# One scatter per pair of experts into two halves, and part of attention's opening moved between the experts' products

**Profile.** The page is one execution under the profiler, slowest core; times in us unless marked ns, Lnnn a source line. Parts: engine busy times, 40 slices in busy tenths (PEclk is TensorE's granted clock), DMA queues, the critical chain, the costliest instruction groups (busy, mean ns, idle before and its releaser), DMA issues. The chain is left out here.

```text
span 3430.3 us, 35343 instructions
## 1 busy us (share of the span) xinstructions
PE 2825.5 (82%) x9605; PEld 1295.8 (38%) x9606; DVE 1462.6 (43%) x2651; ACT 753.9 (22%) x1153; POOL 1194.3 (35%) x851
## 2 busy tenths in 40 slices
PE   5876864899999476278898996883899999999998
PEld 2332321644444233033333334331444444444454
DVE  6999998501110111256656544411232333223332
ACT  4534542200000000023333342000111111111111
POOL 4555655011101011106454430365233333333333
PEclk8988989699999788589999997896899999999999
DMA  4222222110000997405176001244666655665644
GB/s 160 73 64 66 68 61 73 76 46 10 12 12 2 338 337 232 136 0 137 32 197 169 1 1 38 101 168 171 200 140 141 141 122 109 171 162 129 139 88 72
DMA packets 268647, 377.17 MB, mean 110 GB/s; under 512 B 50322, under 2 KB 166355, under 8 KB 268562
## 3 DMA queue, kind: packets, MB, share of 16 engines
q1 hardware_dynamic: 210962, 241.92, 22.0%
q0 software_dynamic: 57600, 134.17, 17.3%
HBM read 232.66 MB, written 160.27 MB: 115 GB/s over the span
## 5 line engine op out<-in xcount | busy, mean ns | idle before, releaser
L1451 PE MATMUL e_psg<-e_wgu,e_xsT 128*128 x1280 | 591.0, 605 | 29.1 <-SPq L1297 16.1
L1330 POOL DMA_INDIRECT out_x<-e_yo,e_dest x160 | 254.9, 1593 | 646.1 <-DMA out_x<-e_yo,e_dest 483.7
L541 PE MATMUL ps_y<-hc,ident 128*128 128x512 f32 x512 | 271.0, 664 | 149.8 <-POOL hc L263 149.2
L263 POOL TENSOR_TENSOR hc<-hs,bcst 128x1024 f32<-128x1024 f32 x128 | 300.5, 2348 | 233.8 <-DVE ps_b L438 233.8
L730 POOL DMA_INDIRECT slots_in<-r_xn,scat x192 | 187.5, 977 | 474.9 <-DVE r_xn L836 415.6
L1451 PEld LDWEIGHTS e_psg<-e_wgu,e_xsT 128*128 128x128 f32 x1280 | 232.0, 191 | 273.1 <-issue 271.7
L1467 PE MATMUL e_pso<-e_wd,e_hT 128*128 x640 | 300.8, 592 | 0.7 <-DVE e_hT L1395 0.7
L1400 DVE TENSOR_TENSOR e_h<-e_psg,e_sg 128x256 f32<-128x256 f32 x160 | 67.9, 425 | 544.5 <-ACT e_sg L1360 544.5
L444 DVE TENSOR_TENSOR_SCAN hs<-dA,ps_b 128x1024 f32<-128x1024 f32 x128 | 292.6, 2286 | 15.0 <-ACT dA L361 10.7
L971 PE MATMUL r_ps_g<-r_xnT,r_wg 128*128 (+1 forms) x480 | 225.8, 615 | 22.7 <-ACT r_sg L761 22.7
L971 PE MATMUL r_ps_u<-r_xnT,r_wu 128*128 (+1 forms) x480 | 217.6, 596 | 5.1 <-issue 4.4
(11 more groups left out here) (329 smaller groups left out, 3522.4 us busy)
## 6 DMA issues: line engine op xcount, KB each, us to landing
e_xs<-slots_in POOLq DMA_DIRECT2D x160, 272.0 KB
slots_in<-zeros SPq DMA_DIRECT2D x160, 256.0 KB, 2.3
bcst<-bc_rows SPq DMA_DIRECT2D x128, 256.0 KB, 4.1
e_wd<-in_wd SPq DMA_DIRECT2D x64, 512.0 KB
e_wg<-in_wg SPq DMA_DIRECT2D x16, 1408.0 KB
e_wu<-in_wu SPq DMA_DIRECT2D x16, 1408.0 KB
e_wgu<-in_wg SPq DMA_DIRECT2D x32, 512.0 KB
e_wgu<-in_wu SPq DMA_DIRECT2D x32, 512.0 KB
```

What stands on the lines that cost most here:

```text
L263: pool.tensor_tensor(hc[:, it % 2, half(h), :], hs[:, it % 2, half(h), :], bc(bcst[:, q, 1, :], 1, HB), ALU.mult).then_inc(sem["hc"], 1)
L541: i = pe.matmul(ps_y[:, t, :], c["ident"][:, :], hc[:, it % 2, t, :], start=False, stop=False, skip_group_check=True)
L1330: pool.indirect_dma_start(out[:, :], bass.IndirectOffsetOnAxis(dest[:, q, 0:1], 0), yo[:, q, :], None, bounds_check=T + P - 1, oob_is_err= ...
L1451: j = pe.matmul(ps_g[:, q % 2, :], xsT[:, q % 2, k, :], wgu[:, bass.ds(e % RING, 1), k, :], start=k == 0, stop=k == KH - 1)
```

**Starting point.**

| what | us |
|---|---|
| time, median of 3 runs | 3425.91 (3424.25 to 3433.65) |
| the profiled execution's own time | 3431.84 |
| span of its trace | 3430.3 |
| TensorE busy over the span | 2825.5 (82%) |
| `expert_stage0`: first fetch issued | 1119.67 |
| `expert_stage0`: the last tile's transposes begin | 1344.79 |
| `expert_stage0`: the last scatter is issued | 1412.17 |
| attention: first load issued | 1420.56 |
| attention: first scores | 1516.40 |

**Task.**

```python
# layer 0, experts: 2048 tokens of 512, E=32 experts, K=4 per token, capacity 64
topw, topi = jax.lax.top_k(probs, K)
pos = (jnp.cumsum(oh, axis=0) * oh).sum(-1) - 1            # place of a token within its expert
xe = jnp.zeros((E, CAP, h)).at[sel, posc].add(x[tok] * valid[:, None])
g = silu(jnp.einsum('ech,ehf->ecf', xe, Wg))               # f = 352
u = jnp.einsum('ech,ehf->ecf', xe, Wu)
ye = jnp.einsum('ecf,efh->ech', g * u, Wd)
out = shared.at[tok].add(ye[sel, posc] * (w * valid)[:, None])
x = x + out
# layer 1, attention: 16 heads of 32, keys from y (ctx_1024) alone, queries from x
q = _ln((layernorm(x) @ Wq + bq).reshape(b, s1, H, HD), qn_w, qn_b)
k = _ln((y_main @ Wk + bk).reshape(b, s2, H, HD), kn_w, kn_b)
k_dca = _ln((y_dca @ Wk_dca + bk_dca).reshape(b, 16, H, HD), kn_dca_w, kn_dca_b)
ctx = _attn(q, k, v) + _attn(q, k_dca, v_dca)
x = x + ctx @ Wo + bo
```

**Modification.** Three things are changed together.

- The residual in DRAM gets a second half of the same size, filled with zeros by GpSimd at the start of the kernel. The first expert of a tile adds into the first half, the second into the second, so one scatter serves both. Attention loads both halves and sums them: batch 0 with a VectorE addition, batches 1 to 3 with DMAs that accumulate.
- The parts of attention's opening that need no residual (the centring of its weights, the keys of batch 0, the keys and values of the 16 extra positions, the masks) move into `expert_stage0`, between the tiles, where they use the memory of x, which is stored in DRAM at that time. Two PSUM banks go to them.
- The ring of tiles has three slots instead of four, the PSUM tiles of the gate and up products one buffer instead of two, and the loops over tiles are unrolled.

```diff
 def mamba_stage(nc, pl0, c, I, D, x):
+                with pool.Fori(0, (T + P) // P) as i:
+                    pool.dma_start(D["x0"][bass.ds(T + P + i * P, P), :].rearrange("p (c z) -> p c z", z=P),
+                                   bc(c["zeros"][:, :], 1, H // P)).then_inc(sem["zfill"], 16)
...
-def expert_stage0(nc, c, I, D):
+def expert_stage0(nc, c, I, D, x, A):
-        RING = 4
+    RING = 3
...
-                def fetch(t, q):
-                    sp.dma_start(xs[:, q, :], D["xs0"][bass.ds(t * P, P), :]).then_inc(landed[q], 16)
...
-                        hold(sp, sem["down"], 1 + i * RING + q - RING + 1, c["held"])
-                        hold(sp, sem["dest"], 1 + i * RING + q - RING + 1, c["held"])
-                        fetch(i * RING + q, q)
+                def fetch(t):
+                    q = t % RING
+                    if t >= RING:
+                        sp.wait_ge(sem["down"], t - RING + 1)
+                        sp.wait_ge(sem["dest"], t - RING + 1)
+                    sp.dma_start(xs[:, q, :], D["xs0"][t * P:(t + 1) * P, :]).then_inc(landed_in[q], 16)
...
+                fetch(0)
+                fetch(1)
+                sp.dma_start(wk[:, :, :], I["wkv"][:, 0:H].rearrange(tiled, p=P)).then_inc(sem["kin"], 16)
+                sp.dma_start(bk[:, :], I["bkv"][:, 0:H].to_broadcast([P, H])).then_inc(sem["kin"], 16)
+                sp.dma_start(ctxT, I["ctxT"][:, 0:S].rearrange(tiled, p=P)).then_inc(sem["kin"], 16)
+                fetch(2)
...
+                fetch(3)
+                sp.dma_start(wq[:, :, :], I["wq"].rearrange(tiled, p=P)).then_inc(sem["qin"], 16)
+                sp.dma_start(bq[:, :], I["bq"].to_broadcast([P, H])).then_inc(sem["qin"], 16)
+                for t in range(4, TILES):
+                    fetch(t)
...
-                    for z in range(2):
-                        if not (first and z == 0):
-                            hold(pool, sem["out"], 16 * (2 * t + z), c["held"])
...
-                        pool.indirect_dma_start(D["x0"][:, :], bass.IndirectOffsetOnAxis(dest[:, q, z:z + 1], 0), yo[:, q, :], None,
-                                                bounds_check=T + P - 1, oob_is_err=False, compute_op=ALU.add)\
-                            .then_inc(sem["out"], 16)
+                def add(t):
+                    pool.wait_ge(sem["yo"], t + 1)
+                    if t > 0:
+                        pool.wait_ge(sem["out"], 16 * t)
+                    pool.indirect_dma_start(D["x0"][:, :], bass.IndirectOffsetOnAxis(dest[:, t % RING, 0:1], 0), yo[:, t % RING, :],
+                                            None, bounds_check=2 * (T + P) - 1, oob_is_err=True, compute_op=ALU.add)\
+                        .then_inc(sem["out"], 16)
...
+                turn_rows(0)
+                for t in range(TILES):
+                    if t + 1 < TILES:
+                        turn_rows(t + 1)
+                    if t > 0:
+                        turn_hidden(t - 1)
+                    up(t)
+                    if t > 0:
+                        down(t - 1)
+                    if 3 <= t < 7:
+                        key(t - 3)
+                    if t == 7:
+                        dca_key()
+                    if 4 <= t < 8:
+                        turn_head("K", t - 4)
+                    if t == 8:
+                        turn_head("KD", 0)
+                        dca_value(0)
+                    if t == 9:
+                        dca_value(1)
+                turn_hidden(TILES - 1)
+                down(TILES - 1)
...
 def attention_stage
-        xn = sb("xn", [P, H])
-        xnT = sb("xnT", [P, KH, P])
+        xn = sb("xn", [P, 2, H])
+        xnT = sb("xnT", [P, 2, KH, P])
...
+                row_in(0)
+                sp.dma_start(acc[:, :, :], D["x0"][T + P:T + P + S, :].rearrange("(t p) h -> p t h", p=P)).then_inc(sem["xhalf"], 16)
...
+                for b in range(1, B):
+                    pool.wait_ge(xin[b], 16)
+                    rows = D["x0"][T + P + b * S:T + P + (b + 1) * S, :].rearrange("(t p) h -> p t h", p=P)
+                    pool.dma_start(x[:, b * TB:(b + 1) * TB, :], rows, accum_op=ALU.add).then_inc(xsum[b], 16)
...
-                key(0, 0)
-                key(0, 1)
-                turn_head("K", 0, 0)
...
-                dca_key()
...
-                dca_value(0)
-                dca_value(1)
                 turn_x(0, 0)
+                turn_x(0, 1)
                 query(0, 0)
-                turn_x(0, 1)
                 query(0, 1)
+                turn_x(0, 2)
                 turn_head("Q", 0, 0)
-                turn_x(0, 2)
                 query(0, 2)
+                turn_x(0, 3)
                 turn_head("Q", 0, 1)
-                turn_x(0, 3)
                 query(0, 3)
```

More of the change, by code:

```diff
@@ L1002, in _, with attention_tiles @@
                     down(b)
-def expert_stage0(nc, c, I, D):
-    FR = F0 - 2 * P
+def attention_tiles(pl):
+    a = {}
+    sb = lambda n, shape, dt=F32: a.__setitem__(n, pl.sb("a_" + n, shape, dt))
+    sb("wk", [P, KC, H])
+    sb("bk", [P, H])
+    sb("wq", [P, KH, H])
+    sb("bq", [P, H])
+    sb("kT0", [P, NG, S])
+    sb("kd", [P, B, NG, ND])
+    sb("dv", [P, 2, NG, HG * HD])
+    sb("hw", [P, 6])
+    sb("hb", [P, 1])
+    sb("one", [P, HD])
+    sb("mix", [P, P])
+    return a
+def expert_stage0(nc, c, I, D, x, A):
+    FR = F0 - 2 * P
+    TILES = E // 2
+    RING = 3
+    HR = 3
+    f3 = "p a b -> p (a b)"
+    assert 2 * CAP == P
+    items = {3: [("K", 0)], 4: [("K", 1), ("KT", 0)], 5: [("K", 2), ("KT", 1)], 6: [("K", 3), ("KT", 2)],
+             7: [("KD", 0), ("KT", 3)], 8: [("KDT", 0), ("VD", 0)], 9: [("VD", 1)]}
+    number = {name: i for i, name in enumerate(n for t in sorted(items) for n in items[t])}
+    heads = [("K", 0), ("K", 1), ("K", 2), ("K", 3), ("KD", 0)]
+    head_no = {name: i for i, name in enumerate(heads)}
     with ExitStack() as ctx:
@@ L1029, in expert_stage0 @@
         spare1 = pl.sb("e0_spare1", [P, 1])
+        which = pl.sb("e0_which", [P, 1])
         mine = pl.sb("e0_mine", [P, 2, K0])
@@ L1032, in expert_stage0 @@
         pad = pl.sb("e0_pad", [P, 2, 1])
-        whose = pl.sb("e0_whose", [P, 2])
         row_f = pl.sb("e0_rowf", [P, 2, 1])
-        dest = pl.sb("e0_dest", [P, RING, 2], I32)
+        dest = pl.sb("e0_dest", [P, RING, 1], I32)
+        mask_r = pl.sb("e0_maskr", [P, HG, HD])
+        mask_c = pl.sb("e0_maskc", [P, HG, DCA])
+        mask_b = pl.sb("e0_maskb", [P, HG, HD])
+        hv = pl.sb("e0_hv", [P, HR, NH])
+        hr = pl.sb("e0_hr", [P, HR, NH])
+        wk, bk, wq, bq, kT, kd, dv, hw, hb, one, mix = (A[n] for n in ("wk", "bk", "wq", "bq", "kT0", "kd", "dv", "hw", "hb",
+                                                                       "one", "mix"))
@@ L1036, in expert_stage0 @@
+        hd = room[:, 8 * H:11 * H].rearrange("p (r h d) -> p r h d", r=HR, h=NH)
+        hsq = room[:, 11 * H:12 * H].rearrange("p (h d) -> p h d", h=NH)
+        ctxT = room[:, 12 * H:14 * H].rearrange("p (k n) -> p k n", k=KC)
         ps_x = pl.ps("e0_psx", [P, 512])
-        ps_g = pl.ps("e0_psg", [P, 2, 512])
-        ps_u = pl.ps("e0_psu", [P, 2, 512])
+        ps_g = pl.ps("e0_psg", [P, 512])
+        ps_u = pl.ps("e0_psu", [P, 512])
         ps_h = pl.ps("e0_psh", [P, 512])
         ps_o = pl.ps("e0_pso", [P, 2, 512])
-        sem = {n: pl.sem("e0_" + n) for n in ("in0", "in1", "in2", "in3", "tr", "xsT", "g", "u", "sg", "h", "htr",
-                                              "hT", "down", "yo", "added", "preset", "iota", "named", "chosen", "dest", "skip", "rowed")}
@@ L1043, in expert_stage0 @@
-        sem["out"] = pl.sem0("e0_out")
-        landed = [sem[f"in{q}"] for q in range(RING)]
+        ps_a = pl.ps("e0_psa", [P, 2, 512])
+        sem = {n: pl.sem0("e0_" + n) for n in (
+            "in0", "in1", "in2", "kin", "qin", "din", "hin", "ctxd1", "maskin", "tr", "xsT", "g", "u", "sg", "h", "htr", "hT",
+            "down", "yo", "out", "preset", "iota", "named", "chosen", "rowed", "dest", "const", "ctxd", "meaned", "centred",
+            "full0", "full1", "free0", "free1", "cent", "sq", "var", "rstd", "hn", "scaled", "mixed", "kdm")}
@@ L1045, in expert_stage0, with bank, landed, emptied @@
+        landed_in = [sem[f"in{q}"] for q in range(RING)]
+        full, free = (sem["full0"], sem["full1"]), (sem["free0"], sem["free1"])
         LOADS = 7
         chunks = [(f, P if f < 2 else FR) for f in range(3)]
-        pl.start_at_one()
+        def bank(name):
+            return number[name] % 2
+        def landed(eng, name):
+            eng.wait_ge(full[number[name] % 2], number[name] // 2 + 1)
+        def emptied(ins, name):
+            ins.then_inc(free[number[name] % 2], 1)
+        def taken(eng, name):
+            eng.wait_ge(free[number[name] % 2], number[name] // 2 + 1)
@@ L1059, in fetch @@
                     for z in range(2):
[L1060 to L1066, removed]
@@ L1067, in _ @@
```

(286 more changed lines are left out.)

360 lines of the change are left out of this document (123 added, 237 removed), and 3 rows, old and new, of the table order.

**Forecast.** The prediction took layer 0's expert stage to be bound by loading its weights. Stage 100 us longer, attention's opening 48 us shorter, zero fill 3 us: 55 us slower, 3481 us, with 3455 to 3506 in 8 of 10 cases.

**After the run.** Slower: a run takes 2.7% more time than it did.

| | before | after |
|---|---|---|
| time, median (8 runs each), us | 3431.52 | 3525.35 (3516.74 to 3531.88) |
| ratio to before | 1 | 1.0268, 95% interval 1.025 to 1.0286 |
| span of the trace, us | 3430.3 | 3516.7 |
| `expert_stage0`, first fetch to attention's first load, us | 300.9 | 429.2 |
| attention's opening, first load to first scores, us | 95.8 | 51.0 |

The change makes the kernel slower by 2.7%. The median of before is over more runs here than ahead of the prediction. Between the two traces the first fetch of the expert stage comes 5.3 us later, the stage takes 128.3 us longer and attention's opening 44.8 us less. That is 88.8 us of the spans' 86.4; the rest of the kernel gives 2.4 us back.

The account below looks back on a forecast made before the run.

Parts of the forecast that it names:

- The main cause: In the expert stage of layer 0, three slots instead of four make load and products alternate; stage ends 100 us later.
- The price of a tile: Expert stage: 14.45 us for a load that stands alone plus 10.5 us from landing to next issue, 25 us a pair.
- The end of the stage: After the last landing, the last pairs' products and the last scatter take about 32 us, ending the stage near 1521.
- Attention's opening: 96 us to first scores become 20 us for loading, summing and statistics plus 28 us for queries: 48 us saved.
- The zero fill: At the kernel's start, the longer fill may cost some microseconds; 3 us in the sum.
- The other side: A lone fetch in the expert stage lands in 10 us, a pair costs 20.5 us, time 3422 us; faster 0.07.

**Why the forecast of a slowdown was right, and its size too small.**

The forecast was 3481 us, 55 us above a base of 3426, in a range of 3455 to 3506. Measured were 3525.35 against 3431.52, 94 us more.

**The main cause, right.** The forecast held that three slots, with TensorE's transposes of tile t+2 standing ahead of the down product of tile t, would make load and products alternate. They do, and that is the main cause of the slowdown. After the change a tile costs 26.96 us from landing to landing on the mean of 13, before it 14.2 for the same tiles, and the DMA engines are busy for 0.53 of that stretch instead of 0.97. It takes both parts. With the three slots kept and only the transposes moved behind the down product, a tile costs 14.94 us and the kernel takes 3355.4 us, 75 faster than before. With the kernel before and only one slot fewer to fetch ahead, a tile costs 27.1 us and the kernel 3580.87. The Trainium skill ("TensorE: Matmul & The Clock Gate", Part 3, What overlaps and what doesn't) says that matmuls start and end in program order. The traces agree: the products whose operands were at hand did not pass transposes that waited 13 to 18 us for a landing.

**The price of a tile, too low.** This is the step that failed, in size and not in mechanism: the time of a fetch that stands alone, 14.45 us forecast and 16.14 measured. The forecast took 10.5 us from a landing to the next issue and 14.45 us for a fetch, 25 us in all. Measured on the mean of 13 tiles: 10.8 and 16.1, or 27.0. The 2.0 us on 13 tiles are some 25 of the 39 us that the forecast lacked (94 against 55). The 14.45 had come from the stage's very first fetch, which has no scatter beside it; it is one value, and the first fetch after the change, without a scatter too, took 15.9 us (1124.95 to 1140.87). In mid-stage the scatter of the tile just finished starts 1.5 us after each fetch and shares the DMA engines with it. Without the scatters (the experts' sum left out) a fetch takes 14.42 us, a tile 25.0, and the kernel 3490.2. The Trainium skill ("DMA: Bandwidth & Descriptors", Issuing engines are not separate DMA queues) has DMAs of all issuing engines run on the same sixteen engines and interleave; the 14.42 and 16.14 us agree.

**The end of the stage, near.** 32 us were forecast from the last landing to attention's first load, 33.6 measured. The sum counts the 13 tiles from the third tile's landing, and that came 0.7 us later than forecast. With the tiles' price, these make the stage grow by 128 us instead of 100.

**Attention's opening, near.** 48 us were forecast to be saved: 20 us to the first transpose of x and 28 to the first scores instead of 96 in all. Measured were 19.9 and 31.1, a saving of 44.8.

**The zero fill, a little more.** 3 us were forecast for it. VectorE's statistics on x, which wait for its load, begin at 40.27 instead of 33.21, and the expert stage starts 5.3 us later. The load of x is issued at 9.51, in the midst of the longer fill, so the fill is the likely cause; no run leaves it out. The timelines of the kernel before and of the kernel after, near their start:

```profile
33.21 9.59 DVE L382 BATCH_NORM_STATS2 st<-x_resid 128x6 f32<-128x512 f32 x16 [15.64 <-DMA x_resid<-in_x]
...
40.27 9.59 DVE L388 BATCH_NORM_STATS2 st<-x_resid 128x6 f32<-128x512 f32 x16 [20.29 <-DMA x_resid<-in_x]
```

**The other side, wrong.** The forecast's strongest way to no loss was a fetch that stands alone and lands in 10 us. None of the 13 after the change came in under 15.3.

Together the terms give 128.3 + 5.3 - 44.8 = 88.8 us between the traces. The 94 between the medians is a few microseconds more, as before and after each vary by some 15 us from run to run.

**What to carry to other kernels.**

Count what is in flight, not the slots: write down in one line which product gives a slot back and which landing the same engine waits for ahead of that product. Here slot t came back only after landing t+2, so four slots meant one fetch in flight and three meant none, and moving four transposes behind the down product was worth 170 us. Where a load is no longer hidden, its price is that of a load with all its neighbours: take it from a place in the trace where the same traffic runs beside it, not from the first one of the stage.

**What the runs showed of the hardware.**

A scatter that adds 128 rows of 2 KB moved 0.26 MB, but lengthened a 4.6 MB fetch beside it by 1.7 us, from 14.42 to 16.14 us on the mean of 13. By bytes alone, an estimate from the fetch's 4.6 MB in 14.42 us, 0.26 MB would have been 0.8 us.

The granted clock fell with the waits: a mean of 0.70 of full speed (2.4 GHz) from 1196 to 1521 of the changed kernel, so part of that stretch ran at the lower of the two levels, and 0.88 with the transposes moved behind the down product, where TensorE waited at most 6.7 us for a landing. The forecast's 10.5 us from a landing to the next issue already held part of its price. Three tiles of the kernel before, whose transposes had waited only 0.9 to 1.6 us, ran at a granted clock of 1.00 and took 8.9 us each (1287.51 to 1296.36 is one); the tile of the 10.5 us had 0.85, and the changed kernel's from 1223.88 to 1234.93, after a wait of 16.6 us, had 0.76 and took 11.05. The difference lies mostly in the gate products, the first long work after a landing: 2.59 us at 1288.49 and 3.70 at 1203.20 in the kernel before, 4.37 at 1225.58 in the changed one, while the up products behind them take 2.53 or 2.54 us in all three. So of the 10.8 us of the changed kernel some 2 us per tile are the clock's, an estimate of 25 us over 13 tiles against a full clock; against the forecast's tile it is 0.3 us per tile.
